# Bias of the values through the output matrices as rows of 512, and two buffers for the inputs' part of the last tiles

**Trace summary.** How to read it: one execution, slowest core, us unless ns; L and a number is a source line. 1 busy time by engine, 2 the same in 40 slices (tenths; PEclk the granted TensorE clock), 3 DMA queues, 4 the chain that set the end, 5 groups by cost and what they waited for, 6 DMA issues and landing times.

```text
span 2982.7 us, 38389 instructions
## 1 busy us (share of the span) xinstructions
PE 2945.2 (99%) x14480; PEld 2483.0 (83%) x14480; DVE 1587.5 (53%) x1976; ACT 1139.0 (38%) x1562; POOL 186.9 (6%) x273
## 2 busy tenths in 40 slices
PE   8999999999999999999999999999999999999997
PEld 7888888888888888888888888898999988888786
DVE  4337354342334734434257666674565542999993
ACT  3235222532223522253223222233333334566684
POOL 4000001001000000100110000001101110000000
PEclk9999999999999999999999999999999999999999
DMA  5222244354322324446395243254555547676511
GB/s 172 98 86 99 98 136 142 131 198 148 120 98 85 101 97 141 146 133 194 139 251 174 57 103 82 57 142 139 144 145 143 155 141 251 227 246 224 214 38 15
DMA packets 270240, 410.87 MB, mean 138 GB/s; under 512 B 19632, under 2 KB 200144, under 8 KB 268960
## 3 DMA queue, kind: packets, MB, share of 16 engines
q1 hardware_dynamic: 242336, 324.59, 35.2%
q0 software_dynamic: 25424, 84.33, 8.6%
q10 hardware_dynamic: 2352, 0.17, 0.1%
HBM read 314.64 MB, written 94.38 MB: 137 GB/s over the span
## 4 chain that ended last, share of the span: by engine, by line
PE 90%; DVE 6%; ACT 1%; issue 1%; DMA 1%; SPq 0%; POOL 0%; DVEq 0%; ACTq 0%; POOLq 0%
PE acc L416 24%; PE acc L418 24%; PE acc L417 24%; PE stat L416 4%; PE stat L417 4%; PE stat L418 4%; PE stat L645 3%; DVE u L2337 1%; DVE sq L2307 1%; DVE u L2295 1%; DVE sq L2315 0%; DVE n L2332 0%; DVE x L172 0%; DMA pre<-in_x_units 0%; PE stat L964 0%
## 5 line engine op out<-in xcount | busy, mean ns | idle before, releaser
L172 DVE TENSOR_TENSOR ws<-raw,ws 128x1024 fp32r<-128x1024 f32 x270 | 320.0, 1222 | 741.2 <-ACT ws L167 741.0
L167 ACT CAST ws<-raw 128x1024 fp32r<-128x1024 f32 x272 | 274.0, 1052 | 819.8 <-PE acc L418 759.0
L416 PE MATMUL acc<-x,ws 128*128 128x512 f32 x1152 | 449.9, 391 | 9.4 <-DVE x L322 9.4
L417 PE MATMUL acc<-x,ws 128*128 128x512 f32 x1152 | 448.9, 390 | 0.0
L418 PE MATMUL acc<-x,ws 128*128 128x512 f32 x1152 | 448.7, 389 | 0.0
L416 PE MATMUL acc<-h,ws 128*128 128x512 f32 x1024 | 399.2, 390 | 0.0
L418 PE MATMUL acc<-h,ws 128*128 128x512 f32 x1024 | 398.4, 389 | 0.0
L417 PE MATMUL acc<-h,ws 128*128 128x512 f32 x1024 | 398.3, 389 | 0.0
L416 PEld LDWEIGHTS acc<-x,ws 128*128 128x128 f32 x1152 | 216.6, 188 | 55.2 <-issue 9.3
L417 PEld LDWEIGHTS acc<-x,ws 128*128 128x128 f32 x1152 | 216.7, 188 | 45.5 <-issue 0.5
L418 PEld LDWEIGHTS acc<-x,ws 128*128 128x128 f32 x1152 | 216.6, 188 | 45.1
(11 more groups left out here) (203 smaller groups left out, 4836.0 us busy)
## 6 DMA issues: line engine op xcount, KB each, us to landing
raw<-in_w_units SPq DMA_DIRECT2D x272, 512.0 KB, 4.1
h<-s_scr SPq DMA_DIRECT2D x256, 256.0 KB, 5.2
s_scr<-tmp POOLq DMA_DIRECT2D x128, 256.0 KB, 3.9
h<-a_scr SPq DMA_DIRECT2D x64, 512.0 KB, 6.2
a_scr<-raw POOLq DMA_DIRECT2D x48, 512.0 KB, 4.9
raw<-in_late_units SPq DMA_DIRECT2D x43, 512.0 KB, 5.7
ri_scr<-stage SPq DMA_DIRECT2D x32, 512.0 KB, 7.1
ri<-ri_scr SPq DMA_DIRECT2D x16, 1024.0 KB, 6.3
```

The lines of the kernel that those rows point to most:

```text
L167: nc.scalar.copy(dst[0], m.raw[:, k, :]).then_inc(s.hi_done, 1)
L172: nc.vector.tensor_tensor(dst[1], m.raw[:, k, :], dst[0].bitcast(F32), ALU.subtract).then_inc(s.lo_done, 1)
L416: nc.tensor.matmul(out, stationary[0], moving[0], start=start, stop=False)
L417: nc.tensor.matmul(out, stationary[0], moving[1], start=False, stop=False)
```

**Timings so far.**

| | before |
|---|---|
| median of 3 runs | 2985.68 us (2985.39 to 2987.49) |
| the profiled execution: its own time | 2984.34 us |
| its span in the profile | 2982.7 us |
| mean granted TensorE clock | 0.995 |
| busy share of the span: TensorE, VectorE, ScalarE | 99%, 53%, 38% |
| the chain that ended last: TensorE, VectorE | 90%, 6% |
| the 64 products of the bias (L964) | 2001.57 to 2011.4 us |
| TensorE waiting for the last load of the inputs' part | 3.8 us, once |

**Reference program.**

```python
# strength e, from the tables, is left out here; B = 1024, N = 4, D = 512, H = 8
sr, si = enc_r(x), enc_i(x)                       # (B, N, D): two dense layers of 2048, a norm, gelu
vr = heads(sr @ Wv_r.T + bv_r)
vi = heads(si @ Wv_i.T + bv_i)
...                                               # w: softmax of the complex scores over N
out_r = einsum('bhnm,bhmd->bhnd', w, vr)          # rows of w add up to 1, so bv passes through
out_i = einsum('bhnm,bhmd->bhnd', w, vi)
attn_r = out_r @ Wo_r.T + bo_r
attn_i = out_i @ Wo_i.T + bo_i
...                                               # interference, measurement, norm, gelu: z, (B, 512)
h = concatenate([z, r_x], axis=1)
h = maximum(h @ W_top1 + b_top1, 0)               # the part of r_x is made early and kept
h = maximum(h @ W_top2 + b_top2, 0)
y = h @ W_top3
```

**Patch.** The bias now goes through the output matrices the other way round: the two columns of `bv` are the stationary operand and rows of 512 columns of the matrix move, 16 products in all, between the last weighing of tile 0 and the value product behind it. ScalarE copies the two rows of 512 to `raw`, and eight products with two rows of contraction, behind that value product, turn them into the columns that the reduction reads. The inputs' part of tiles 5 and 7 gets a second buffer, in a part of `h` that the measurement of tile 3 has read; loads 6 and 7 wait one `top` less than before, and for the load ahead of them.

```diff
@@ -953,22 +953,33 @@
     pe.wait_ge(s.masked, 4 * STEPS_Q)
     turn(0)
     value(0, 0, 1)
-    def project_bias():
+    def bias_rows():
 
         pe.wait_ge(s.lo_done, 2 * (LATE_PAIR + 4))
         pe.wait_ge(s.bv_done, 2)
-        for e in range(2 * C):
-            ri, ec = divmod(e, C)
+        pe.wait_ge(s.wt_lo, 2)
+        for ri in range(2):
             for j in range(PAIRS):
                 for part in range(2):
-                    last = nc.tensor.matmul(m.stat[:, 3, 2 * e:2 * e + 2], matrix(m, 2 + ri, j, bass.ts(ec, P))[part],
-                                            m.bv[:, ri, j, :], start=j == 0 and part == 0, stop=j == PAIRS - 1 and part == 1)
+                    last = nc.tensor.matmul(m.stat[0:2, 2 + ri, :], m.bv[:, ri, j, :], matrix(m, 2 + ri, j, slice(0, D))[part],
+                                            start=j == 0 and part == 0, stop=j == PAIRS - 1 and part == 1)
+            last.then_inc(s.bias_done, 1)
+
+    def bias_columns():
+
+        pe.wait_ge(s.table_loaded, 16)
+        pe.wait_ge(s.bv_done, 4)
+        for e in range(2 * C):
+            last = nc.tensor.matmul(m.stat[:, 3, 2 * e:2 * e + 2], m.raw[0:2, 0, bass.ts(e, P)], m.table[0:2, 0:2],
+                                    start=True, stop=True)
         last.then_inc(s.bias_done, 1)
 
     def tile(i, k, more):
         t = i * 2 + k
         for g in range(GROUPS):
             weigh(t, g)
+            if isinstance(t, int) and t == 0 and g == GROUPS - 1:
+                bias_rows()
             if g + 2 < GROUPS:
                 value(i, k, g + 2)
             elif more:
@@ -976,7 +987,7 @@
                 if g + 2 == GROUPS:
                     turn(t + 1)
         if isinstance(t, int) and t == 0:
-            project_bias()
+            bias_columns()
             pe.wait_ge(s.bo_done, 1)
         project(t, more)
 
@@ -998,6 +1009,13 @@
             act.wait_ge(s.wf_hi, t * 4)
             act.wait_ge(s.wf_lo, t * 4)
         nc.scalar.copy(m.wt[:, 0, :], m.stat[:, 2, 0:P]).then_inc(s.wt_hi, 1)
+
+    def copy_bias_rows():
+
+        act.wait_ge(s.lo_done, 2 * (LATE_PAIR + 4))
+        for ri in range(2):
+            act.wait_ge(s.bias_done, ri + 1)
+            nc.scalar.copy(m.raw[0:2, 0, bass.ts(ri, 512)], m.stat[0:2, 2 + ri, :]).then_inc(s.bv_done, 1)
 
     def ot_hi(t, g):
         if g == 0 and (not isinstance(t, int) or t):
...
     def tile(t, _, more):
         for g in range(GROUPS):
             ot_hi(t, g)
+            if isinstance(t, int) and t == 0 and g == GROUPS - 1:
+                copy_bias_rows()
...
-        dve.wait_ge(s.bias_done, 1)
+        dve.wait_ge(s.bias_done, 3)
@@ -1255,6 +1275,14 @@
 
     place = m.h[:, 0, 0:2048] if x == ROWS else m.h[:, 1, bass.ts(x if x < ROWS else x - KEPT, 2048)]
     return place.rearrange("p (b a c r) -> p b a c r", a=2, b=2, c=C)
+
+
+PART_SPARE = (5, 7)
+
+
+def x_part(m, x):
+
+    return m.h[:, 1, 6144:6656].bitcast(F32).rearrange("p (c r) -> p c r", c=C) if x in PART_SPARE else m.x_part[:, :, :]
 
 
 def minus_sup(m):
@@ -1603,7 +1631,7 @@
             st = [m.z_t[:, part, bass.ts(c, P)] for part in range(2)]
             product(nc, bank(m, TOP_BANK), st, matrix(m, 1, c, slice(0, D)), c == 0, False)
         for c in range(C):
-            last = nc.tensor.matmul(bank(m, TOP_BANK)[:, bass.ts(c, P)], m.x_part[:, c, :], m.table[:, :],
+            last = nc.tensor.matmul(bank(m, TOP_BANK)[:, bass.ts(c, P)], x_part(m, x)[:, c, :], m.table[:, :],
                                     start=False, stop=c == C - 1)
         last.then_inc(s.topped, 1)
 
@@ -2666,9 +2694,13 @@
 
 def final_pool(nc, pool, io, m, s):
     def load_x_part(x):
-        if x:
-            pool.wait_ge(s.topped, x)
-        pool.dma_start(m.x_part[:, :, :], io.top_scr[:, :, bass.ts(x, P)].rearrange("c p r -> p c r")).then_inc(s.x_part_loaded, 16)
+        if x == PART_SPARE[0]:
+            pool.wait_ge(s.measured, ROWS)
+        elif x:
+            pool.wait_ge(s.topped, x - (x > PART_SPARE[0]))
+        if x >= PART_SPARE[0]:
+            pool.wait_ge(s.x_part_loaded, 16 * x)
+        pool.dma_start(x_part(m, x), io.top_scr[:, :, bass.ts(x, P)].rearrange("c p r -> p c r")).then_inc(s.x_part_loaded, 16)
 
     pool.wait_ge(s.attn_done, 2 * C * TILES)
     pool.wait_ge(s.stored_top, 16 * C * HALVES)
```

**Effect.** The kernel needs nearly the same time, 0.28% less.

| | before | after |
|---|---|---|
| median of 8 runs each | 2985.69 us (2985.25 to 2987.49) | 2977.55 us (2974.24 to 2980.37) |
| ratio of the times, 95% interval | | 0.9972 (0.9963 to 0.9981) |
| the profiled execution: its own time | 2984.34 us | 2977.31 us |
| its span | 2982.7 us | 2975.6 us |
| mean granted TensorE clock | 0.995 | 0.998 |

The change makes the kernel 8.1 us faster by the medians, 5.7 to 11.0 us by the interval. The page after, its span, the line of busy engines and that of the clock: the shares are what they were.

What follows compares the result with a forecast made beforehand. In both changed places the chain of waits was taken to run through TensorE. Bias and clock 5.0 us, the last load 2.0 and its half clock 1.1 sum to 8.1 us: 2977.6 us, range 2975.0 to 2981.2 us.

Steps and rivals of the forecast that it cites:

- The bias costs TensorE 7.2 us in place of 10.1: First tile of the values: the bias's products, waits and reduction fall from 10.1 to 7.2 us, so 2.9 us are saved.
- the wait for the last cut: First tile: TensorE, asked for the rows at about 1996.0, waits about 1 us while VectorE cuts the last matrix until 1996.76.
- the rows: First tile: 16 products of 512 columns for the bias cost 16 x 0.23 = 3.7 us.
- the columns: First tile: eight full float32 products behind the next value product, perhaps two passes each, cost 1.2 to 2.4, say 2.1 us.
- the wait for the reduction: First tile, behind the column products: the reduction costs 0.4 us.
- TensorE keeps its clock, which gives back 2.1 us at the output products: First tile, behind the bias: ten output products at 0.23 us each instead of 4.4 us together, 2.1 us saved.
- All behind follows: Behind the first tile: everything later moves forward with the 5.0 us saved there.
- The last tile's load comes early and saves 2.0 us: Last tile: the load of the inputs' part starts at about 2944, lands long before it is needed, and saves 2.0 us.
- The half clock behind that wait goes too, counted at two thirds, 1.1 us: Last tile: with less idle time the stretch at 0.52 probably goes, some 1.7 us, counted at two thirds, 1.1 us.
- The strongest way to the other side, that products with two stationary columns drop the clock for themselves and the value products,: First tile: 24 value products at 0.44 instead of 0.23 us; costs over 8 us, about 2987 us; slower overall given 0.04.

**Why the time fell, and where the prediction hit.**

The measured 8.1 us (2985.69 to 2977.55 us; forecast 2977.6) come from two places, each shown by doing it alone: with the bias as rows alone the kernel was 3.0 to 8.1 us faster, with the second buffer alone also 3.0 to 8.1 us. The two medians, 4.9 and 5.4 us, add up to more than 8.1 us, which these intervals allow; the sizes below are those of single traces. The main cause in the first is TensorE's clock, about 4.4 of 5.1 us in the trace, 2.4 us of it by an estimate; in the second it is a wait of 3.79 us for a load that fell to 1.71 us, with 1.6 us of half clock behind it that went in the profiled execution. That forecast and median agree within 0.1 us is luck: the interval is 5.7 to 11.0 us, and the last term below came out at different sizes in different traces.

*The bias costs TensorE 7.2 us in place of 10.1.* Measured: 12.77 in place of 15.92 us between the last weighing and the first output product, 3.15 us in place of the forecast 2.9. Term by term: the wait for the last cut 0.84 (1.0 forecast, though its own times, 1996.0 and 1996.76, give 0.8), the rows 3.7 (3.7), the columns 1.9 (2.1), the wait for the reduction 0.27 (0.4 with what goes with it). The columns are two passes each, as supposed: the trace has 16 records for eight products.

*Where these 2.9 us come from* the forecast left open: it took the old stretch whole, at its mean clock of 0.71, and the new small products at the old mean of 0.15 us, where they took 0.12. By the stretches of the 64 products in the kernel before, in the columns length, busy PE and PEld, clock, DMA share and GB/s, the mean hides two levels:

```profile
2001.50:2006.00 4.50, 4.43 (x40) 4.46 (x40) 0.98 0.66 165
2006.00:2011.20 5.20, 5.20 (x26) 5.20 (x25) 0.50 0.00 0
```

At full clock a product takes 0.11 us (4.5 us for 40), at half clock 0.2. By these figures all 64 at full clock would be about 7.2 us, an estimate; so 2.4 of the 3.15 us saved are the clock that fell under the narrow products, and only some 0.7 us is less work. (In the other four traces with the 64 products the clock fell under them too; they took 9.1 us in two and 10.0 us in two, in place of 9.8.) Moving the 64 products earlier, without changing them, left them at 10 us and made the kernel 0.3 to 5.7 us slower.

*TensorE keeps its clock, which gives back 2.1 us at the output products.* Measured 1.98 us (ten products in 2.45 us in place of 4.43). Whether it needed the place as well as the form is open: with the same rows right ahead of their columns, behind the value product, eight output products still ran at half clock, in the one execution of that order. Together the clock makes about 4.4 of the 5.1 us of the first tile.

*All behind follows.* It did: with the bias as rows alone the gain reached the end; from the eleventh output product to the seventh tile's product with the inputs' part the profiles before and after took 938.59 and 939.06 us.

*The last tile's load comes early and saves 2.0 us.* Measured 2.08 us: TensorE's idle time went from 3.79 to 1.71 us, and what is left is VectorE cutting the values of the last tile. The old wait was in part that of a slow load: it took 7.9 us, issued while a store of results was in flight, and such loads were slow in all traces. In 3.3 us, as the others took, it would have landed at 2959.3 us, ahead of the values at 2961.8, an estimate; so moving the store is a rival to the second buffer that no run tried.

*The half clock behind that wait goes too, counted at two thirds, 1.1 us.* Here the single trace after the change shows 1.6 us. In the kernel before, 18 unused products put into the wait freed the same 12 products of their half clock, 1.6 us, but 0.9 us of it came back at the last 12 products of the kernel, which then ran at half clock. So it isn't a steady gain. With the second buffer three traces give 16.61, 17.87 and 21.69 us for the last part, from the seventh tile's product with the inputs' part to VectorE's last operation: full clock throughout, half clock for the last 12 products, and half clock for most of it, at the same order of work there and a wait of 1.6 to 1.7 us. In the third the clock fell ahead of that wait. With one buffer and no filling the same part took 20.30 to 20.88 us in three traces. Beside the saved wait the term was thus about +1.6, +0.3 and -3.5 us, and what decides between them stays open. Over 11 runs the second buffer alone gave at least 3.0 us, of which the wait explains 2.1 us, so some 0.9 us or more came besides; that it is this clock isn't shown. The times after the change lie within some 6 us, and those of the kernel before within 12.6 us in 35 runs, so the spread does not need the second buffer.

*The strongest way to the other side, that products with two stationary columns drop the clock for themselves and the value products,* didn't come at the place that the change gave them: the clock was 1.00 from 1997 to 2012 us. (40 products at 0.21 us more each are 8.4 us, which gives 2986.0 us and not the 2987 us put down for it.) With the same rows behind the value product some clock was lost, in one execution.

**What to carry to other kernels.**

Before pricing a run of small products by their mean, split it by granted clock: the products may be cheap and the clock that they lower dear, for themselves and for what stands behind them. Turn such products round so that the long side moves; that full-width work between them and the next small ones helps is a hint of one execution. Where a kernel waits for a last load, a second buffer saved the wait in all three traces that have it (1.6 to 1.7 us in place of 3.8 to 4.4); the clock behind a shorter wait has to be looked at in several traces, up to the kernel's end, before it is counted.

**What the runs showed of the hardware.**

TensorE's engine was busy and its clock fell all the same: 64 products of two columns ran 4.5 us at full clock, then at 0.50 (1.2 GHz), with hardly any idle time. Products of 512 columns are 0.43 us apart at that level and 0.23 us at full clock. The Trainium skill, page "TensorE: Matmul & The Clock Gate", section "Wait — 56ns, not 53.3ns?", has 0.427 and 0.216 us for them: the first agrees; at full clock this kernel's products, each with a load of its own, are 0.01 to 0.02 us further apart.

Loads of the stationary operand, in the trace after the change (count, then duration in ns, lowest, median and highest, then first and last start): two columns of 128 rows, and 128 columns of two rows.

```profile
L964 PEld LDWEIGHTS stat<-x,bv x16: 80/83/87, 1998.1 to 2001.4; 128*2 128x2 f32 x16
```

```profile
L973 PEld LDWEIGHTS stat<-table,raw x16: 181/187/187, 2007.6 to 2009.2; 2*128 2x128 f32 x16
```

The load goes by its columns, 83 against 187 ns, not by its rows. The same page, section "LDWEIGHTS (loading the stationary operand)", says this too; by its formula 128 columns are an estimated 107 ns, and for float32 the 187 ns measured here decide.

Of the loads of 256 KB for the inputs' part most took 3.3 to 3.6 us from issue to landing. In the five traces with one buffer the last load took 7.9 to 9.1 us; in the three with two buffers it took 3.3 us, and the first into the second buffer 8.6 to 10.2 us, without a wait of TensorE. In all eight traces the 16 loads issued while a store of 0.5 KB of results was in flight took 5.1 to 10.2 us, and the 40 others 3.3 to 3.6 us, the first load of each kernel (6.5 to 6.8 us) left aside. No run takes the store away, so that it is the cause is not shown. Another load sets where the first tile of the values starts: TensorE's wait for rows of the encoders ahead of the scores was 0.2 to 3.6 us in the eight traces, and the first score product came between 1520.7 and 1526.0 us. Where 2.2 us or more were waited, the clock fell behind the wait in three traces of four (0.91 from 1500 to 1520 us), and stayed at 1.00 in the fourth.

The spread of the times goes with the mean granted clock of a run: of 35 runs of the kernel before, the three at 0.993 took 2991.2 to 2994.9 us and the six at 0.996 took 2982.3 to 2986.5 us; 0.003 of the span is 9 us.
